# GpSimd's rotation sum ahead of the piece's split, the value projection ahead of the attend, and the change-over's rotation work spread over slots

## What was changed

It touches the four engines' orders in layer 1.

- GpSimd, plain attention: `f_rope_sum` of head k+3 stands right after `f_qk_lo`, ahead of the piece's split, the residual and the rest of the slot.
- TensorE, plain attention: `f_v_project` stands ahead of `f_attend` instead of after `f_project`.
- VectorE, change-over: rotations of heads 0 to 2 are given one half a slot in the last five slots of the cross-attention, where slot (N-2, 3) had two halves and (N-1, 1) two. The rows of batch 1 (`f_rows(1, 0)` and `f_rows(1, 1)`) go from VectorE to ScalarE, into slots (N-1, 0) and (N-1, 3); `f_var(2)` goes two slots forward, to (N-2, 1).
- Turns, copies, low parts and inner rows of batches 2 and 3 have other slots.

```diff
-    turn_slot = {1: 1, 2: 10, 3: 20}
-    copy_slot = {1: 2, 2: 12, 3: 21}
-    low_group = {1: 1, 2: 4, 3: 6}
+    turn_slot = {1: 1, 2: 10, 3: 24}
+    copy_slot = {1: 2, 2: 12, 3: 25}
+    low_group = {1: 1, 2: 5, 3: 9}
...
-    inner_slot = {10: (1, 0), 11: (1, 1), 25: (2, 0), 26: (2, 1), 28: (3, 0), 29: (3, 1)}
+    inner_slot = {10: (1, 0), 11: (1, 1), 20: (2, 0), 21: (2, 1), 22: (3, 0), 23: (3, 1)}
...
                     f_prob_turn(n, j)
                     if not (first and j == 0):
                         f_out_project(n - (j == 0), (j - 1) % 4)
+                    if not last:
+                        f_v_project(n + 1, j // 2, j % 2)
                     f_attend(n, j)
...
                     if not last:
                         f_project(n + 1, j)
-                        f_v_project(n + 1, j // 2, j % 2)
...
+                    if n == N - 1 and j in (0, 3):
+                        f_rows(1, j // 3)
...
                 if n == N - 2 and j == 1:
+                    f_var(2)
                     dve.wait_ge(s_bias, 32)
...
                 if n == N - 2 and j == 3:
-                    f_rows(1, 0)
-                    f_rows(1, 1)
                     dve.wait_ge(s_wsbias, 1)
                     dve.wait_ge(s["qT"], 2 * N - 1)
                     f_rope(0, 0, 0)
+                if n == N - 1 and j == 0:
                     f_rope(0, 0, 1)
-                if n == N - 1 and j == 0:
-                    f_var(2)
                 if n == N - 1 and j == 1:
                     dve.wait_ge(s["qT"], 2 * N)
                     f_rope(0, 1, 0)
+                if n == N - 1 and j == 2:
                     f_rope(0, 1, 1)
-                if n == N - 1 and j == 2:
+                if n == N - 1 and j == 3:
                     f_rope(0, 2, 0)
...
                     if not (last and j >= 2):
                         f_qk_lo(n + (j + 2) // 4, (j + 2) % 4)
+                    if not (last and j >= 1):
+                        f_rope_sum(n + (j + 3) // 4, (j + 3) % 4)
                     if j < 2:
                         f_split_piece(n, j)
...
-                    if not (last and j >= 1):
-                        f_rope_sum(n + (j + 3) // 4, (j + 3) % 4)
```

More of the change, by code:

```diff
@@ L1029, in f_turn @@
             def f_turn(b):
[L1031 to L1034, removed]
+                pe.wait_ge(f["rows_act" if b else "rows"], 2 * b if b else 2)
                 done(pe, f["hi"], 4 * b if b > 1 else 0)
```

## What the kernel has to compute

```python
x = x + _L0_xattn_ref(_layernorm(x), ctx_2048, ctx_2048)
x = x + _L0_ffn_ref(_layernorm(x), L0_ffn_weight, L0_ffn_norm_weight)
x = x + _L1_xattn_ref(_layernorm(x), ctx_2048, ...)      # 16 heads, 4 key/value heads
x = x + _L1_ffn_ref(_layernorm(x), ...)                  # _attention, then _moe
# _L1_ffn_ref:
q = (h @ wq + bq).reshape(b, s, H, HD).transpose(0, 2, 1, 3)
k = (h @ wk + bk)...;  v = (h @ wv + bv)...
q = q * cos + _rotate_half(q) * sin
k = k * cos + _rotate_half(k) * sin
scores = jnp.einsum('bhqd,bhkd->bhqk', q, k) / math.sqrt(HD)
scores = jnp.where(causal, scores, min)
probs = softmax(scores);  out = jnp.einsum('bhqk,bhkd->bhqd', probs, v)
return out @ wo + bo
```

## The kernel as it stood

| what | value |
|---|---|
| median of 3 runs | 716.63 us (716.0 to 717.93) |
| the profiled execution: own time / span | 716.29 us / 714.5 us |
| PE busy | 632.6 us (89%) |
| DVE busy | 619.1 us (87%) |
| ACT busy | 551.5 us (77%) |
| POOL busy | 506.9 us (71%) |
| mean granted TensorE clock | 0.956 |
| first attend of the plain attention | 375.19 us from the span's start |
| attend of its slot 60 | 638.41 us |

### Its profile

How to read it: one execution, slowest core, us unless ns; L and a number is a source line. 1 busy time by engine, 2 the same in 40 slices (tenths; PEclk the granted TensorE clock), 3 DMA queues, 4 the chain that set the end, 5 groups by cost and what they waited for, 6 DMA issues and landing times. The chain is left out here.

```text
span 714.5 us, 18779 instructions
## 1 busy us (share of the span) xinstructions
PE 632.6 (89%) x6069; PEld 543.3 (76%) x6069; DVE 619.1 (87%) x1918; ACT 551.5 (77%) x1498; POOL 506.9 (71%) x613
## 2 busy tenths in 40 slices
PE   2545699999999999998789999999999999994996
PEld 1434589989999999987578888888888888873465
DVE  5988799999998999998679999989999999984587
ACT  6961599899999899989467888888878887883741
POOL 2564577888777887888647888888887788774351
PEclk9755999999999999999899999999999999998899
DMA  9501201111111111111100000000000000000001
GB/s 308 181 0 38 18 23 32 38 32 31 32 31 33 39 30 32 31 33 30 31 8 9 10 9 9 9 10 9 9 8 11 8 9 8 10 9 31 1 22 38
DMA packets 36480, 22.55 MB, mean 32 GB/s; under 512 B 10912, under 2 KB 34592, under 8 KB 36128
## 3 DMA queue, kind: packets, MB, share of 16 engines
q1 hardware_dynamic: 36384, 21.35, 10.4%
HBM read 20.29 MB, written 1.05 MB: 30 GB/s over the span
## 5 line engine op out<-in xcount | busy, mean ns | idle before, releaser
L1604 DVE SCALAR_TENSOR_TENSOR rope_b<-ps,small,const 64x256 f32<-64x256 f32 x256 | 123.7, 483 | 8.2
L1840 POOL TENSOR_TENSOR qkT<-rope_a,qkT 128x512 f16<-128x512 f32 x64 | 74.2, 1159 | 54.6 <-ACT qkT L1339 54.6
L1055 PE MATMUL ps<-hT,w_fqkv 128*128 128x256 f16 x768 | 95.5, 275 | 0.0
L1833 POOL TENSOR_TENSOR rope_a<-rope_a,rope_b 128x512 f32<-128x512 f32 x64 | 81.4, 1272 | 7.2 <-DVE rope_b L1604 7.2
L1055 PEld LDWEIGHTS ps<-hT,w_fqkv 128*128 128x128 f16 x768 | 75.8, 99 | 8.7
L1008 PE MATMUL ps<-probT,vpair 128*128 128x128 f16 (+1 forms) x768 | 64.3, 234 | 7.8 <-DVE oT L1560 7.7
L1541 DVE CUSTOM_DVE_ANT_0 prob<-ps,mask,small 128x192 f32<-128x192 f32 (+1 forms) x128 | 56.7, 480 | 14.8 <-issue 14.3
L1267 ACT ACTIVATE prob<-prob,neg_max 128x192 f32<-128x192 f32 (+1 forms) x128 | 64.0, 501 | 6.4 <-DVE neg_max L1541 6.3
L1008 PEld LDWEIGHTS ps<-probT,vpair 128*128 128x128 f16 x768 | 56.3, 98 | 12.8 <-issue 9.5
L1791 POOL TENSOR_TENSOR rope_b<-rope_b,qk_raw 128x512 f32<-128x512 f32 x32 | 40.7, 1271 | 34.2 <-DVE qk_raw L1516 34.1
L1276 ACT ACTIVATE prob<-prob,inv_sum 128x192 f32<-128x192 f32 (+1 forms) x128 | 57.9, 500 | 5.0 <-DVE inv_sum L1549 4.4
(11 more groups left out here) (243 smaller groups left out, 1829.9 us busy)
## 6 DMA issues: line engine op xcount, KB each, us to landing
w_fo<-in_L_xattn_wq SPq DMA_DIRECT2D x2, 1024.0 KB, 9.6
w_fo<-in_L_xattn_wo SPq DMA_DIRECT2D x2, 1024.0 KB, 5.5
piece<-in_L_ffn_wq SPq DMA_DIRECT2D x16, 128.0 KB, 2.2
piece<-in_L_ffn_wk SPq DMA_DIRECT2D x16, 128.0 KB, 2.2
piece<-in_L_ffn_wv SPq DMA_DIRECT2D x16, 128.0 KB, 2.1
piece<-in_L_ffn_wo SPq DMA_DIRECT2D x16, 128.0 KB, 2.0
piece<-in_L_ffn_we SPq DMA_DIRECT2D x32, 64.0 KB, 1.9
x<-in_x SPq DMA_DIRECT2D x2, 512.0 KB, 6.1
```

The lines of the kernel that those rows point to most:

```text
L1055: last = nc.tensor.matmul(bank(j % 2, 256 * i, 256 * i + 256), m.w_fqkv[:, w, c, i, bass.ds(h * HD, HD)], hT[:, a, c, bass.ds(b * S, S)], ...
L1604: nc.vector.scalar_tensor_tensor(out=rope_b[to, j % 2, cols], in0=bank(j % 2)[of, cols], scalar=f_bias[of, i, h:h + 1], in1=sinT[of], op0= ...
L1833: nc.gpsimd.tensor_tensor(rope_a[:, j % 2], rope_a[:, j % 2], rope_b[:, j % 2], ALU.add).then_inc(f["rope"], 1)
L1840: nc.gpsimd.tensor_tensor(m.qkT[:, j % 2, 1], rope_a[:, j % 2], m.qkT[:, j % 2, 0], ALU.subtract).then_inc(f["qlo"], 1)
```

## A guess before measuring

TensorE (about 4.20 us a slot) and VectorE (about 4.2 us) were taken as nearly full, with a two-slot loop of 8.6 us after the change. 716.6 less 5 (plain attention) less 3 (change-over) gave 708.6 us, range 703.5 to 714.

## Measured

Change in run time: -0.54%.

The changed kernel takes 713.62 us (median of 19 runs, 712.38 to 715.61), the kernel before 717.83 us beside it (19 runs). The ratio is 0.9946, 95% interval 0.9936 to 0.9956: 3.9 us faster by the ratio, where 8 us were forecast. The direction was right, the size about half.

A forecast was written before the change was run, and what follows sets the result against it.

The forecast's parts named there:

- The sum waits no longer, and ScalarE comes sooner: Plain attention: GpSimd's rotation sum no longer waits for the split, so ScalarE's exponentials start 0.4 to 0.5 us sooner.
- The value projection fills TensorE's wait: Plain attention: the value projection, 0.66 us, fills TensorE's wait ahead of the attend, 12.2 us in all.
- The query and key projection comes later, and a two-slot loop of 8.6 us takes over: Plain attention: the projection comes 0.6 us later after the turn, VectorE's rotation needs it; the loop gives 4.30 us a slot.
- 5 us over 60 slots: Plain attention: 4.30 us a slot against 4.387 us, a gain of 0.09 us a slot, 5 us in all.
- TensorE needs about 4.20 us: Plain attention before the change: TensorE's own work in a slot of 4.387 us, by its start-to-start distances.
- VectorE needs about 4.2 us: Plain attention before the change: VectorE's own work in a slot of 4.387 us, nearly full, waiting for ScalarE.
- The change-over gives 3 us: Change-over: TensorE's 3.71 us stall and half clock ease, about 2.3 us of VectorE's work leaves; net gain 3 us.
- the price: Change-over: ScalarE's copy of head 0 waits behind a later half rotation and sum, about 1.8 us.
- The strongest way to the other side: Plain attention: VectorE waits every slot, 4.45 us each; loop loses 4 us, change-over's stall only moves: 720 us; slower, chance 0.08.

## Review

### Why the time fell by half of what was forecast

The kernel became faster by the sum and the change-over, and only by half of the forecast because the value projection ahead of the attend makes the query and key projection late. GpSimd's rotation sum ahead of the split makes the kernel 4.8 us faster alone (ratio 0.9933), the largest of the three parts. The change-over alone gives 2.2 us (0.9969). The value projection ahead of the attend takes 2.7 us back: with it put behind the query and key projection again the changed kernel reaches 0.9908 instead of 0.9946. The three add up to 4.3 us; the change measured 3.9.

**The sum waits no longer, and ScalarE comes sooner: right.** ScalarE's waits for the sum were 20.9 us in all and are gone. With the sum alone moved, most of the slots of between 4.32 and 4.84 us (the disturbed ones) went back to 4.29 us, and the undisturbed ones stayed at 4.29. There TensorE is held by turn, ScalarE's copy and attend, 0.2 us a slot. The sum's worth lay in the disturbed slots alone; the prediction worked with one average slot.

**The value projection fills TensorE's wait: right, and worth nothing.** The wait is gone, but alone the move measured 1.0004 (0.9989 to 1.0018).

**The query and key projection comes later, and a two-slot loop of 8.6 us takes over: the mechanism is right.** It is seen in the changed kernel's timeline, two slots from 504 us:

```profile
504.11 0.48 DVE L1600 SCALAR_TENSOR_TENSOR rope_a<-ps,small,const 128x256 f32<-128x256 f32 x1 [0.19 <-PE ps L1052]
...
506.34 0.40 ACT L1346 ACTIVATE prob<-prob,neg_max 128x128 f32<-128x128 f32 x1 [0.32 <-DVE neg_max L1617]
...
507.96 0.80 ACT L1355 ACTIVATE prob<-prob,inv_sum 128x128 f32<-128x128 f32 x2 [0.28 <-DVE inv_sum L1626]
...
508.81 0.31 PEld L1091 LDWEIGHTS ps<-const,prob 128*128 128x128 f32 x3 [0.35 <-ACT prob L1355]
...
509.85 0.82 PE L1067 MATMUL ps<-w_fqkv,hT 128*128 128x256 f16 x6
...
510.51 0.82 PE L1100 MATMUL ps<-probT,vpair 128*128 128x256 f32 x4
...
511.16 1.47 PE L1052 MATMUL ps<-hT,w_fqkv 128*128 128x256 f16 x12
...
512.67 0.48 DVE L1600 SCALAR_TENSOR_TENSOR rope_a<-ps,small,const 128x256 f32<-128x256 f32 x1 [0.19 <-PE ps L1052]
```

The ring is projection, rotation, row maximum, exponential, reciprocal, scaling, turn. Rotation, exponential, scaling and turn begin by waiting for the step before them; row maximum and reciprocal have no wait here, they come in VectorE's order behind its rotation halves. Then value projection (509.85), attend and projection run on TensorE without a gap, and the rotation waits again. 504.11 to 512.67 is 8.56 us. Two slots take 8.57 us in one pair and 8.75 us in the next, by the attends (4.10 and 4.47, 4.10 and 4.65): once in four slots TensorE also stands 0.2 us for nothing that the profile shows (14 times, 3.2 us in all). That the late projection closes this ring, and not the late attend, was shown in both directions. With the attend as late but half of the projection ahead of it, a slot takes 4.10 us (one in four 4.26) and the kernel 703.6 us, ratio 0.9812. With the attend early and the projection late (the value projection between them) it takes 719.49 us, ratio 1.003; about 1.5 us of that belong to another thing, a fall of the clock ahead of these slots.

**5 us over 60 slots: here the prediction failed.** The step is the gain in the plain attention: a loop of 4.30 us a slot set against 4.387 us, 0.09 us a slot. 4.387 us was an average that held the disturbed slots and a first slot of 5.20 us; 4.30 us was close to the best case of the loop, and was set for every slot. The changed kernel repeats 4.10, 4.47, 4.10 and 4.65 us, 4.33 on the mean; its first slot takes 5.76 us and its eleventh 5.20. Its average over the same 60 slots is (635.28 - 373.79) / 60 = 4.358 us: a gain of 0.03 us a slot, 1.7 us. With the value projection put back, the 63 slots take 270.39 us, 4.2 us less than before; with it ahead they take 272.82 us, 1.8 us less. Set against the undisturbed 4.29 us of before, the loop of 4.30 us was itself no gain. Those two numbers side by side would have said that the value projection's part of the change wins nothing.

**"TensorE needs about 4.20 us", "VectorE needs about 4.2 us": both too high.** With half of the projection ahead of the attend both run slots of 4.10 us. In the kernel before, attend to projection is 0.76 us, in slots in which the attend had just waited:

```profile
503.99 0.73 PEld L1103 LDWEIGHTS ps<-probT,vpair 128*128 128x128 f32 x4 [0.24 <-ACT probT L1366]
503.99 0.92 PE L1103 MATMUL ps<-probT,vpair 128*128 128x256 f32 x4
...
504.75 1.47 PE L1055 MATMUL ps<-hT,w_fqkv 128*128 128x256 f16 x12
```

Without that wait it is 0.65 us (510.51 to 511.16 in the changed kernel). There the attend's first weight load starts at 510.40 us, 0.11 us ahead of its matmuls; after the wait the two start together.

**The change-over gives 3 us: right in the trace, less in the time.** It gives 3.46 us up to the first attend. TensorE's stall of 3.71 us behind VectorE's row copies and rotations became 1.51 us and the half clock behind it is gone, while a stall of 2.22 us came a slot later; the price, ScalarE standing for head 0's sum, was put at 1.8 us and is 2.51 us. Alone and timed the change-over gives 2.2 us (1.3 to 3.2 by the interval). 0.5 us are lost again in the plain slots; the rest of the difference is within the noise.

**The strongest way to the other side was that the late projection makes VectorE wait in every slot, 4.45 us each, 720 us in all.** It did not come in the changed kernel, where VectorE waits 28 times in 63 slots, 8.1 us. But it was the right danger: with the value projection between attend and projection a slot took 4.42 us and the kernel 719.49 us.

The Trainium skill, Perfetto Trace Analysis, section Optimization Strategies, says: "When the matmul engine is idle waiting for other engines to finish their work, optimize those engines that are blocking the critical path to keep the matmul engine going." The runs agree: the sum ahead, which shortens the path through GpSimd and ScalarE, gave 4.8 us alone. They add that filling the idle time with a piece of TensorE's own work, without shortening the others' path, measured 1.0004, and that half of the query and key projection in its place, which starts the others' path sooner, made the changed kernel 9.6 us faster.

### What to carry to other kernels

Where an engine waits once a slot, as TensorE does here, ask of each piece that could fill the wait which ring it delays. In this kernel the piece whose result the ring waits for belonged there (half of the query and key projection: 703.6 us), and the one that the ring doesn't wait for did not (the value projection: 713.62 us). And set a loop that you work out against the undisturbed slots of before, not against an average that holds the disturbed ones; what stretches those is a term by itself.

### What the runs showed of the hardware that was not expected

The same stretch of program, with the same stall, fell to half clock in one execution and not in four others. In the changed kernel TensorE stands 2.22 us from 353.4 us on, and its clock stays at full. A line of these windows has the busy time and the count of instructions of PE, PEld, DVE, ACT and POOL, then the granted clock, the DMA share and GB/s:

```profile
353.00:355.00 2.00, 0.42 (x4) 0.18 (x2) 0.89 (x5) 1.35 (x4) 1.92 (x3) 1.00 0.00 0
355.00:357.00 2.00, 1.35 (x17) 1.30 (x18) 0.89 (x3) 1.77 (x7) 1.92 (x4) 1.00 0.31 87
```

In the kernel with the value projection between, the same stall of 2.22 us ends at 354.14 us, and the granted clock then is 0.50, 1.2 GHz instead of 2.4:

```profile
352.00:354.00 2.00, 0.00 (x0) 0.00 (x0) 0.84 (x3) 1.85 (x5) 1.92 (x4) 0.99 0.00 0
354.00:356.00 2.00, 1.86 (x14) 1.63 (x15) 0.97 (x3) 1.77 (x7) 1.92 (x4) 0.50 0.34 109
```

The attend behind it takes 1.76 us instead of 0.99, and the change-over 1.55 us more. The other three kernels with this change-over (it alone, the value projection put back, half of the projection ahead) show the stall at 2.23 us and the clock at full. Behind the stall of 3.71 us of the old change-over the clock was at half in each of three traces: the projection there took 2.72 us in the kernel before, 2.67 with the sum alone moved and 2.77 with the value projection alone moved, instead of 1.47. The Trainium skill, TensorE: Matmul & The Clock Gate, section What's actually happening, says of the slow start that "it's run-variable" with the gate's phase at the kernel's start. These rows show such a variation for a fall in the middle of a kernel. For a forecast it means that the clock behind a stall of 2.2 us is a term with a chance, here one trace in five, and that behind the stall of 3.7 us it was there each time.
